# Two graph-attention layers in one program: layer 1 prepared inside layer 0, rows renumbered, opening reordered

## Chip, cores and metric

The kernel runs on one core of a Trainium2 chip. The metric is the device time of one execution in microseconds.

## What is computed

Two layers over 8192 nodes with 128 features and a dense 0/1 adjacency of 8192 x 8192 int32 (268 MB). Cut to what matters:

```python
h = jnp.maximum(_layernorm(x, axis=-1), 0.0)
x = x + gnn0(h, W0, a0, adj)      # layer 0
h = jnp.maximum(_layernorm(x, axis=-1), 0.0)
x = x + gnn1(h, W1, a1, adj)      # layer 1

# in both: h = input @ W ; e = leaky_relu(h @ a_src[:, None] + h @ a_dst[None, :])
#          att = softmax over the neighbours of each row, masked by adj
# layer 0: att below THR is dropped, att *= number of neighbours, elu(h + att @ h)
# layer 1: att @ h
```

## The kernel before

The exponential of the leaky relu is taken apart: for a row i and a column j the weight is proportional to max(r_i, rho_j) times D_j. So a 128 x 1024 tile of weights is one VectorE operation (line 909: maximum of the spread row r with the column rho, times the edge byte), D is folded into h beforehand (`fold`, line 905), and a 129th column of h gives the row sums. A verdict (`path`) says whether the fast path is allowed; a general path stands behind an If and is not run with these inputs.

**Tiling.** The 8192 rows fall into 8 groups of 1024 (`NG`, `G` tiles of 128). For a group, 64 tiles of 128 columns are formed one after the other in a ring of four buffers (`RING`), and TensorE multiplies each with h in 8 products of 128 x 129 (line 916), each of which is two passes; eight accumulators take half of PSUM, and the groups alternate between the halves.

**Edges.** Every group's adjacency is read from memory in two chunks of 32 pieces of 128 x 1024 int32 (0.52 MB). POOL issues a gather for each piece (line 199), with row numbers from the table `piece_rows`, into 6 buffers. ScalarE turns each piece into bytes by a steep sigmoid (line 209, `mask_piece`), in layer 0 with the count of neighbours. VectorE transposes 32 x 32 blocks (line 225, `turn_edges`), 8 transposes per chunk, two of which make an edge block of 8 tiles. The transposes for the next chunk stand at the fixed tiles 15, 17, 19, 24, 25, 27, 29 and 31 of each half group. Two of the 16 chunks are stored in the first pass and reread in layer 1 (`KEPT`), the other 14 are gathered again.

**Stages.** `constants` makes the identity and the index table. Then, for each layer, `prepare` runs in a block of its own: it loads x in 4 parts, takes statistics (line 381), the variance chain, a square root on ScalarE (line 481), the inverse, normalises 64 tiles (line 405), transposes on TensorE (line 523), relu on ScalarE (line 500), product with W and two extra columns (line 531), keeps h (486) and the two extra columns (488), and then finds the extremes (427 to 449), the exponentials (510 to 514), and writes r to memory to read it back spread over all partitions (350, 353, 897). In layer 0 it also masks and turns the first chunk. Then the block of the fast path follows, then the block of the general path. In layer 0 the end of a group (`finish`, lines 1035 to 1068) is spread over the next group's tiles 5, 7, 9, 34 and 36, with the elu on ScalarE (992, 994). The blocks follow each other with a barrier, and each engine reads the verdict at each If.

**Rows.** In the layout before, partition q of a piece holds 32 neighbouring rows in each quarter of the partitions; x and out move in runs of one row, 512 bytes.

Of the kernel before, what the change touches and what calls it, by code (L numbers as in the profile page):

```python
# [13 lines left out]
ALU = mybir.AluOpType  # L14
ACT = mybir.ActivationFunctionType
# [11 lines left out]
FZ = F + 1  # L27
ALPHA = 0.2
# [15 lines left out]
XP = 4  # L44
# [17 lines left out]
KEPT = [0, 1]  # L62
PASSES = list(range(NG * COLS)) + [c for c in range(NG * COLS) if c not in KEPT]
# [14 lines left out]
def kernel_program(nc, x, adj, W0, a0, W1, a1, out):  # L78
# [15 lines left out]
    with ctx:  # L94
# [12 lines left out]
        h_all = sb("h_all", [P, T, FZ])  # L107
# [3 lines left out]
        ones = sb("ones", [P, P])  # L111
        a_three = sb("a_three", [P, 3])
        rows_of = sb("rows_of", [P, BK, P])
# [11 lines left out]
        path = sb("path", [P, 2], I32)  # L125
        path_f = sb("path_f", [P, 2])
# [6 lines left out]
        edges_kept = sb("edges_kept", [P, 1])  # L133
# [10 lines left out]
        x_res = sb("x_res", [P, ACCS, F])  # L144
        h_res = sb("h_res", [P, ACCS, F])
        y = sb("y", [P, F])
        y_exp = sb("y_exp", [P, F])
        rest = sb("rest", [P, F])
        x_out = sb("x_out", [P, ACCS, F])
# [12 lines left out]
        r_mid = nc.dram_tensor("r_mid", [1, N], F32, kind="Internal").ap()  # L162
        d_mid = nc.dram_tensor("d_mid", [1, N], F32, kind="Internal").ap()
# [18 lines left out]
        def rows_in(ap):  # L182
            return ap.rearrange("(b t j) f -> b j t f", b=BK, j=BP)

        def each_quarter():
            return [(b, slice(b * BP, (b + 1) * BP)) for b in range(BK)]
# [16 lines left out]
        def mask_piece(act, n):  # L203
            g, c, h, k, a = piece(n)
            act.wait_ge(adj_in_loaded[n % NA], 16 * (n // NA + 1))
            if n >= PIECES and k == 0 and a == 0:
                act.wait_ge(turned, turn_number(n // PIECES - 1, h, SUBS - 1))
            counted = cnt[g % 2][:, a, 2 * k + h, c:c + 1] if n < NG * COLS * PIECES else None
            nc.scalar.activation(pack_bytes[h][:, k, a], adj_in[n % NA],  # L209
                                 ACT.Sigmoid, bias=half_step[:, 0:1], scale=STEEP,  # L210
                                 accum_out=counted).then_inc(masked, 1)

        def turn_number(turn, h, s):
            return turn * HALVES * SUBS + h * SUBS + s + 1
# [14 lines left out]
        def constants():  # L229
            made = sem("constants_made")  # L230
            with nc.Block() as block:  # L231
                @block.gpsimd
                def _(pool):
                    nc.gpsimd.memset(ident[:], 0.0).then_inc(made, 1)
                    pool.wait_ge(made, 1)
                    nc.gpsimd.affine_select(out=ident[:], in_=ident[:], compare_op=ALU.not_equal, fill=1.0,
# [25 lines left out]
        def prepare(layer, x_in, W_in, a_in):  # L262
# [68 lines left out]
            with nc.Block() as block:  # L331
                @block.sync
                def _(sp):
# [21 lines left out]
                    if first:  # L355
                        sp.wait_ge(h_stored, 16 * Q)
# [973 lines left out]
```

## Time and profile before

| what | us |
|---|---|
| median of 3 runs | 2141.18 (2135.61 to 2146.15) |
| the profiled execution | 2132.47 |
| its span | 2130.70 |
| TensorE busy | 1942.4 (91%) |
| VectorE busy | 1731.3 (81%) |
| ScalarE busy | 1439.2 (68%) |
| bytes read and written | 541.2 and 21.1 MB |

Busy is the time in which an engine executes, and idle time of an engine says something only where another waits for it. The table of windows gives, for a stretch of the span, the busy time of each engine with its number of instructions, then the granted TensorE clock as a share of 2.4 GHz, the busy share of the 16 transfer engines and their rate. A timeline lists instructions in order of time, with equal ones merged (x8), and in brackets the idle time ahead of them and what ended it.

### The profile page before, as it was taken

To read this page: it belongs to the slowest core of one execution; us is meant where nothing else is said; L and a number is where in the kernel's file an instruction comes from. 1 tells how busy PE (TensorE), PEld (TensorE's weight loads), DVE (VectorE), ACT (ScalarE), POOL (GpSimd) and SP (SyncE) were. 2 spreads that over 40 slices of the span, in tenths; PEclk is the share of its full clock that TensorE was granted. 3 is DMA by queue.
4 is the path that set the end of the run, shared out by engine and by line. 5 is a ranking of instruction groups with operands and counts; after the bars stand their busy time and mean duration, and the time that the engine had idled before them with its cause. 6 is when DMAs were issued, how large, how long until landed. Compare 5 with 4: busy or idle time off the path is not lost. (4 is left out here: it accounts for less than half of the span.)

```text
span 2130.7 us, 39108 instructions
## 1 busy us (share of the span) xinstructions
PE 1942.4 (91%) x16852; PEld 1922.7 (90%) x16852; DVE 1731.3 (81%) x1989; ACT 1439.2 (68%) x1661; POOL 1170.9 (55%) x971
## 2 busy tenths in 40 slices
PE   0578999999999999999965799999999999999997
PEld 0478999999998999999965799999999999999997
DVE  4557878888888897798846689888898989898885
ACT  2957878887877887778104356776777777887710
POOL 3426756676766666666000355666767666767600
PEclk9678999999999999999987899999999999999999
DMA  7889979897987979888202877887888989888910
GB/s 198 264 329 360 342 262 332 274 339 262 330 288 264 328 274 311 293 282 274 80 12 81 347 277 251 283 309 276 289 308 296 307 300 326 293 312 277 321 45 12
DMA packets 204539, 565.00 MB, mean 265 GB/s; under 512 B 18880, under 2 KB 76608, under 8 KB 202048
## 3 DMA queue, kind: packets, MB, share of 16 engines
q0 software_dynamic: 138240, 503.38, 67.7%
q1 hardware_dynamic: 66112, 58.99, 8.9%
q8 instruction: 134, 2.20, 0.4%
q14 instruction: 53, 0.43, 0.1%
HBM read 541.20 MB, written 21.10 MB: 264 GB/s over the span
## 5 line engine op out<-in xcount | busy, mean ns | idle before, releaser
L916 PE MATMUL psum<-h_all,arena 128*128 128x129 f32 x16384 | 1862.7, 276 | 50.1 <-DVE arena L909 28.5
L916 PEld LDWEIGHTS psum<-h_all,arena 128*128 128x128 f32 x16384 | 1850.9, 193 | 60.9 <-issue 54.4
L199 POOL DMA_INDIRECT arena<-in_adj_dram,piece_rows x960 | 1161.8, 1210 | 855.9 <-ACT arena L209 478.1
L209 ACT ACTIVATE arena<-arena,half_step 128x1024 uint8<-128x1024 int32 x960 | 1337.2, 1440 | 395.7 <-DMA arena<-in_adj_dram,piece_rows 209.9
L909 DVE SCALAR_TENSOR_TENSOR arena<-arena,rho_col 128x1024 f32<-128x1024 f32 x1024 | 1283.1, 1278 | 264.0 <-PE psum L916 181.2
L225 DVE STREAM_TRANSPOSE arena<-arena 128x1024 f32<-128x1024 f32 x240 | 296.2, 1236 | 26.9 <-ACT arena L209 22.4
L209 ACT ACTIVATION_READ_ACCUMULATOR arena<-arena,half_step 128x1 f32 x512 | 90.9, 177 | 0.0
L992 ACT ACTIVATE arena<-arena 128x1024 f32<-128x1024 f32 x8 | 8.5, 1058 | 112.6 <-DVE arena L1048 109.2
L523 PE MATMUL psum<-ident,arena 128*128 128x128 f32 x128 | 28.0, 360 | 54.7 <-DVE arena L405 54.7
L523 PEld LDWEIGHTS psum<-ident,arena 128*128 128x128 f32 x128 | 21.8, 190 | 56.0 <-DVE arena L405 55.3
L531 PE MATMUL psum<-arena 128*128 128x131 f32 x256 | 48.1, 348 | 23.4 <-ACT arena L500 23.4
L531 PEld LDWEIGHTS psum<-arena 128*128 128x128 f32 x256 | 42.8, 251 | 28.6 <-ACT arena L500 28.4
L381 DVE BATCH_NORM_STATS2 arena<-arena 128x6 f32<-128x128 f32 x128 | 25.5, 278 | 26.4 <-DMA arena<-in_x_dram 23.1
L405 DVE TENSOR_SCALAR arena<-arena 128x128 f32<-128x128 f32 x128 | 33.5, 346 | 0.3
L209 ACT ACT_TABLE_LOAD x13 | 16.7, 1283 | 19.1 <-PEq L231 12.8
L500 ACT ACTIVATE arena<-psum 128x512 f32<-128x512 f32 x32 | 19.4, 608 | 12.6 <-PE psum L523 12.5
L486 ACT ACTIVATE h_all<-psum 128x512 f32<-128x512 f32 x32 | 19.3, 604 | 7.2 <-PE psum L531 6.4
L536 PE MATMUL psum<-ident,arena 128*128 128x128 f32 x2 | 0.9, 473 | 25.2 <-DMA a_three<-in_L_gnn_a_dram 25.2
L536 PEld LDWEIGHTS psum<-ident,arena 128*128 128x128 f32 x2 | 0.4, 180 | 25.3 <-DMA a_three<-in_L_gnn_a_dram 25.3
L481 ACT ACTIVATE arena<-arena 128x16 f32<-128x16 f32 x8 | 1.7, 216 | 31.3 <-DVE arena L390 31.3
L905 DVE TENSOR_TENSOR h_all<-h_all,D_col 128x1024 f32<-128x1024 f32 x16 | 19.5, 1220 | 0.0
L1048 DVE SCALAR_TENSOR_TENSOR arena<-psum,inv,arena 128x128 f32<-128x128 f32 x64 | 17.8, 342 | 0.0
(99 smaller groups left out, 183.4 us busy)
## 6 DMA issues: line engine op xcount, KB each, us to landing
arena<-in_adj_dram,piece_rows POOLq DMA_INDIRECT x960
edgesT<-arena SPq DMA_DIRECT2D x8, 1024.0 KB, 9.1
arena<-edgesT SPq DMA_DIRECT2D x8, 1024.0 KB, 8.7
arena<-r_mid SPq DMA_DIRECT2D x2, 3072.0 KB, 24.4
arena<-in_x_dram SPq DMA_DIRECT2D x16, 256.0 KB, 8.4
h_mid<-h_all SPq DMA_DIRECT2D x16, 256.0 KB
arena<-h_mid SPq DMA_DIRECT2D x8, 512.0 KB
arena<-in_x_dram SPq DMA_DIRECT2D x32, 128.0 KB
```

What stands on the lines that cost most here:

```text
L199: pool.indirect_dma_start(adj_in[n % NA], None, adj_pieces, bass.IndirectOffsetOnAxis(ap=piece_rows[:, column:column + 1], axis=0))\
L209: nc.scalar.activation(pack_bytes[h][:, k, a], adj_in[n % NA], ACT.Sigmoid, bias=half_step[:, 0:1], scale=STEEP, accum_out=counted).then_i ...
L225: nc.vector.transpose(edge_words[:, block % ER, h], pack_words[h][:, s * SBT:(s + 1) * SBT])\
L381: last = nc.vector.bn_stats(st[:, t, :], x_all[:, t, :])
L405: last = nc.vector.tensor_scalar(hn[:, t, :], x_all[:, t, :], mean[:, t:t + 1], rstd[:, t:t + 1], ALU.subtract, ALU.mult)
L486: nc.scalar.activation(h_all[:, tiles, 0:F], h_ps[q % 2][:, :, 0:F], ACT.Identity)\
L500: nc.scalar.activation(hnT[q % 2], hn_ps[q % 2], ACT.Relu, accum_out=hn_sums[:, q:q + 1])\
L523: last = nc.tensor.transpose(hn_ps[q % 2][:, i * P:(i + 1) * P], hn[:, q * QT + i, :], ident[:])
L531: last = nc.tensor.matmul(h_ps[q % 2][:, i, :], hnT[q % 2][:, i * P:(i + 1) * P], W_ext, start=True, stop=True)
L905: nc.vector.tensor_tensor(h_all[:, c, 0:F], h_all[:, c, 0:F], D[:, c].to_broadcast([P, T // FOLDS, F]), ALU.mult).then_inc(h_folded, 1)
L909: return nc.vector.scalar_tensor_tensor(wT.rearrange("p (k n) -> p k n", k=BK), r_of(g), rho_col[:, j:j + 1], edge_bytes[:, (g * NSUB + j ...
L916: last = nc.tensor.matmul(acc_tile(g, k), wT[:, k * P:(k + 1) * P], h_all[:, j, :], start=(j == 0 and k % 2 == 0), stop=(j == T - 1), skip ...
```

## The change

Eight things are changed in one go:

- The blocks become one: `constants`, `prepare`, the two fast paths and the verdict of layer 0 are one program per engine (`sync_fast`, `scalar_fast`, `tensor_fast`, `vector_fast`, `pool_fast`). One verdict is read at the end, and the general program behind it would do both layers again.
- Layer 1's preparation of a group is done inside layer 0 after the group's finish: statistics and variance at tile 37 of the next group, inverse at 44, normalising at 45 and 46 (VectorE), transposes behind tile 49 and products behind tile 53 (TensorE), square root ahead of piece 18, relu ahead of piece 29 and keep behind piece 31 of the next chunk (ScalarE). h of layer 1 goes to `h1_mid` in memory, as h_all is still in use, and is read back after the last sum of layer 0. Only the last group is prepared between the layers.
- Rows are renumbered, so that a partition holds 8 neighbouring rows of x, h and out per group (4 KB runs). The gathers' neighbouring partitions then read rows 32 apart, and the mask stores its bytes with a step of 128 bytes instead of 4.
- The index table is made for the first group first and for the rest behind the 33rd gather.
- In the opening x comes in 8 parts, statistics and root go in two halves, and VectorE instead of ScalarE does the relu and keeps h with its extra columns. Only three of the first chunk's eight transposes stand ahead of the first tile, the others at tiles 1, 3, 5, 9 and 11.
- r of the first group is spread by TensorE: the identity times r (one VectorE operation), then two products with ones into PSUM, from which the first group's tiles are formed. The other 7 groups' r comes through memory as before, in one load.
- d no longer goes through memory in the fast program.
- Several buffers share space.

In the parts below come the mask, the index table and the gathers, `sync_fast`, `scalar_fast`, `tensor_fast` and `vector_fast` in this order. `load_xr(g)` waits for the transposes of group g - 1 on TensorE, and `store_h1(g - 1)` for ScalarE's keep.

```diff
-            nc.scalar.activation(pack_bytes[h][:, k, a], adj_in[n % NA],
+            nc.scalar.activation(pack_bytes[h][:, k, a].rearrange("p (m j) -> p j m", j=BP),
+                                 adj_in[n % NA].rearrange("p (j m) -> p j m", j=BP),
                                  ACT.Sigmoid, bias=half_step[:, 0:1], scale=STEEP,
...
-                                       pattern=[[BP * BK * COLS, T], [N // BK * BK * COLS, BK], [1, COLS]],
-                                       base=b * COLS, channel_multiplier=BK * COLS).then_inc(made, 1)
+                                        pattern=[[N // LC, t1 - t0], [N // LC * LC, BK], [BK, COLS]],
+                                        base=b + (c * CT * P + t0) * (N // LC), channel_multiplier=CT * (N // LC)))
+            indices(0, 0, G)
+            for n in range(len(PASSES) * PIECES):
+                load_piece(pool, n)
+                if n == PIECES:
+                    indices(0, G, CT)
+                    indices(1, 0, CT)
...
+            for g in range(1, NG):
+                load_hr(g)
+                store_x(g - 1)
+                load_xr(g)
+                store_h1(g - 1)
+            sp.wait_ge(h1_stored, 16 * (NG - 1))
+            sp.wait_ge(summed, NG * T)
+            for i in range(NG - 1):
+                sp.dma_start(h_all[:, part_of(1, i), 0:F], h1_mid[i].rearrange("p (t f) -> p t f", f=F))\
+                    .then_inc(h1_loaded, 16)
...
+            for s in range(1, NG * COLS + 1):
+                for i in range(PIECES):
+                    if s % COLS == 0 and s >= 4 and i == 18:
+                        deviation(1, s // COLS - 2, part_of(1, s // COLS - 2))
+                    if s % COLS == 0 and s >= 4 and i == 29:
+                        keep_zT(s // COLS - 2)
+                    mask_piece(act, s * PIECES + i)
+                    if s % COLS == 0 and s >= 4 and i == PIECES - 1:
+                        keep_h(s // COLS - 2)
+                    if s % COLS == 1 and s >= 3 and i == BK * BK:
+                        elu((s - 3) // COLS)
+            elu(NG - 1)
+            deviation(1, NG - 1, part_of(1, NG - 1))
+            keep_zT(NG - 1)
+            keep_h(NG - 1)
+            exps(1)
...
+                        if g >= 1 and j == 49:
+                            turn_z(1, g - 1)
+                        if g >= 1 and j == 53:
+                            products(1, g - 1)
+                for i in range(2):
+                    c = slice(i * 512, (i + 1) * 512)
+                    last = nc.tensor.matmul(r_ps[:, c], ones[:], r_diag[:, c], start=True, stop=True)
...
+            turn_late = {1: TURN_ORDER[3], 3: TURN_ORDER[4], 5: TURN_ORDER[5], 9: TURN_ORDER[6], 11: TURN_ORDER[7]}
+            finish_at = {5: 0, 7: 1, 9: 2, 34: 3, 36: 4, 37: 5, 44: 6, 45: 7, 46: 8}
+            for step in range(9):
+                finish_0(NG - 1, step)
+            extreme_values(1)
+            diagonals(1)
+            dve.wait_ge(exps_ready, 2)
+            dve.wait_ge(h1_loaded, 16 * (NG - 1))
+            dve.wait_ge(h_kept[1], 2 * NG)
+            fold(1, 0)
+            dve.wait_ge(r_spread, 2)
```

## Rows read from the trace of the kernel before

**Rows 1.** The page, costliest groups: busy us, mean ns | idle before, releaser.
```profile
L916 PE MATMUL psum<-h_all,arena 128*128 128x129 f32 x16384 | 1862.7, 276 | 50.1 <-DVE arena L909 28.5
L209 ACT ACTIVATE arena<-arena,half_step 128x1024 uint8<-128x1024 int32 x960 | 1337.2, 1440 | 395.7 <-DMA arena<-in_adj_dram,piece_rows 209.9
...
L992 ACT ACTIVATE arena<-arena 128x1024 f32<-128x1024 f32 x8 | 8.5, 1058 | 112.6 <-DVE arena L1048 109.2
...
L209 ACT ACT_TABLE_LOAD x13 | 16.7, 1283 | 19.1 <-PEq L231 12.8
...
L486 ACT ACTIVATE h_all<-psum 128x512 f32<-128x512 f32 x32 | 19.3, 604 | 7.2 <-PE psum L531 6.4
```

**Rows 2.** Table of windows: us, busy us (instructions) per engine, clock, transfers, GB/s.
```profile
0.00:188.00 188.00, 95.77 (x616) 88.82 (x616) 103.12 (x265) 121.98 (x210) 80.95 (x80) 0.82 0.84 275
160.00:200.00 40.00, 31.79 (x231) 31.43 (x230) 31.10 (x27) 34.09 (x49) 27.94 (x25) 0.83 0.99 354
440.00:640.00 200.00, 198.91 (x1774) 198.34 (x1773) 176.12 (x169) 162.22 (x221) 135.53 (x108) 1.00 0.88 301
1400.00:1800.00 400.00, 396.09 (x3523) 394.20 (x3522) 353.91 (x353) 303.35 (x222) 270.62 (x220) 1.00 0.87 300
```

**Rows 3.** TensorE's timeline in layer 0: start us, us, what [idle before].
```profile
129.98 31.20 PE L916 MATMUL psum<-h_all,arena 128*128 128x129 f32 x256 [9.54 <-DVE arena L909]
...
227.27 0.96 PE L1008 MATMUL psum<-quarter_counts,rows_of 128*128 128x8 f32 x8
...
895.47 2.17 PE L916 MATMUL psum<-h_all,arena 128*128 128x129 f32 x12 [0.71 <-issue]
...
1064.38 0.96 PE L1008 MATMUL psum<-quarter_counts,rows_of 128*128 128x8 f32 x8
```

**Rows 4.** TensorE's timeline between the layers.
```profile
1065.19 34.19 PE L916 MATMUL psum<-h_all,arena 128*128 128x129 f32 x304
...
1139.51 2.01 PE L531 MATMUL psum<-arena 128*128 128x131 f32 x8
...
1169.08 2.22 PE L531 MATMUL psum<-arena 128*128 128x131 f32 x16
...
1187.23 28.04 PE L916 MATMUL psum<-h_all,arena 128*128 128x129 f32 x224 [9.79 <-DVE arena L909]
```

**Rows 5.** VectorE's timeline between the layers.
```profile
1107.04 1.23 DVE L1068 TENSOR_TENSOR arena<-arena 128x1024 f32<-128x1024 f32 x1
...
1126.80 3.19 DVE L381 BATCH_NORM_STATS2 arena<-arena 128x6 f32<-128x128 f32 x16 [3.23 <-DMA arena<-x_mid]
...
1135.23 0.24 DVE L396 RECIPROCAL arena<-arena 128x16 f32<-128x16 f32 x1
...
1136.35 4.20 DVE L405 TENSOR_SCALAR arena<-arena 128x128 f32<-128x128 f32 x16
...
1172.05 0.24 DVE L427 TENSOR_REDUCE arena<-sd_col 128x1 f32<-128x64 f32 x1 [7.39 <-ACT sd_col L488]
...
1174.74 0.25 DVE L449 TENSOR_SCALAR lin<-sd_col,top 128x64 f32<-128x64 f32 x1
...
1185.80 1.28 DVE L909 SCALAR_TENSOR_TENSOR arena<-arena,rho_col 128x1024 f32<-128x1024 f32 x1 [5.25 <-DMA arena<-r_mid]
```

**Rows 6.** Timelines of VectorE and POOL in the opening.
```profile
187.88 1.25 DVE L225 STREAM_TRANSPOSE arena<-arena 128x1024 f32<-128x1024 f32 x1 [4.50 <-issue]
...
13.58 1.12 POOL L199 DMA_INDIRECT arena<-in_adj_dram,piece_rows  x1 [3.27 <-POOLq L231]
```

**Rows 7.** All groups by line and shape, the small ones.
```profile
L244 POOL IOTA piece_rows<- 32x512 int32 x4 | 7.9, 1971 | 0.4
...
L510 ACT ACTIVATE r_col<-lin 128x64 f32<-128x64 f32 x2 | 0.5, 256 | 3.6 <-DVE lin L449 3.6
...
L903 DVE COPY h_all<-D_col 128x64 f32<-128x64 f32 x2 | 0.5, 226 | 4.7 <-issue 3.2 <-PEq L331 1.5
...
L459 DVE COPY edges_kept<-flag 128x1 f32<-128x1 f32 x1 | 0.2, 153 | 0.0
```

More of the change, by code:

```diff
@@ new lines, in kernel_program @@
+        res_loaded = sem(p + "res_loaded")
+        out_ready = sem(p + "out_ready")
+        x_stored = sem(p + "x_stored")
+        out_stored = sem(p + "out_stored")
+        x_all = part(N, N).rearrange("p (t f) -> p t f", f=F)
+        at = 4 * N
+        wTs = [part(at + i * GW, GW) for i in range(RING)]
+        at += RING * GW
+        xr, hr, yy, ye = [part(at + i * GW, GW) for i in range(4)]
+        at += 4 * GW
+        assert at <= 5 * N
+        zTs = [yy, ye]
+        r_diag = hr
@@ new lines, in kernel_program, with tiles, in_tiles, eight @@
+        xo = hr
+        sds = [sd_col, sd_next]
+        mean_cols = hr[:, 0:P]
+        TP = T // XP
+        def tiles(ap):
+            return ap.rearrange("p (t f) -> p t f", t=G)
+        def in_tiles(ap):
+            return ap.rearrange("(c p t) f -> c p t f", c=COLS, p=P)
+        def eight(i):
+            c, t = divmod(i * TP, CT)
+            return c, slice(t, t + TP)
+        def eight_of(ap, i):
+            c, t = eight(i)
+            return in_tiles(ap)[c, :, t, :]
+        def part_of(layer, i):
+            return slice(i * TP, (i + 1) * TP)
@@ L262, in prepare, with general_prepare @@
[L262 removed]
+                    pool_fast(pool)
+        def general_prepare(layer, x_in, W_in, a_in):
             first = layer == 0
[L264 to L265 removed]
+            x_all = weights[0].rearrange("p (t f) -> p t f", f=F)
+            hn = weights[1].rearrange("p (t f) -> p t f", f=F)
             at = 4 * N
@@ L276, in prepare @@
             at += P
-            d_rows, r_rows = [part(at + i * P, P) for i in range(2)]
-            at += 2 * P
+            d_rows = part(at, P)
+            at += P
             mean_cols = part(at, P)
@@ L1111, in weigh_risk, with wait_in, groups_of @@
-        def weigh_risk():
-            ready, counted = sem("risk_counted"), sem("risk_flagged")
-            with nc.Block() as block:
+        def wait_in(eng, sm, it, per_group, value):
+            if value > 0:
+                eng.wait_ge(sm, it * (2 * per_group) + value)
+        def groups_of(eng, groups, group):
+            group(0, 0)
+            group(0, 1)
+            with eng.Fori(0, (groups - 4) // 2) as it:
+                group(it, 2)
+                group(it, 3)
+            group(0, groups - 2)
+            group(0, groups - 1)
@@ L1299, in kernel_program, with _ @@
-        constants()
-        for layer, x_in, W_in, a_in, x_to in ((0, x, W0, a0, x_mid), (1, x_mid, W1, a1, out)):
-            prepare(layer, x_in, W_in, a_in)
-            run_paths(layer, fast_path_0(x_in, x_to) if layer == 0 else fast_path_1(x_in, x_to),
-                      general_path(layer, x_in, x_to))
+                    if_flagged(dve, 3)
+                @block.gpsimd
+                def _(pool):
+                    if_flagged(pool, 4)
+        fast_program()
+        general_program()
```

1445 lines of the change are left out of this document (830 added, 615 removed).

## The prediction

> **What bounds the kernel now.** I read the busy shares first, then the table of windows, then TensorE's timeline, and last the timelines of the engines around each gap in it. TensorE carries the kernel: 16,384 passes in the two aggregations, two for each 128-column product [rows 1]. In the steady stretches it is busy 99% of the time at the full clock, while VectorE stands at 88%, ScalarE at 81% in layer 0 and 76% in layer 1, and the transfers at 0.88 with 301 GB/s [rows 2]. So the cover is thin: nothing else bounds, but three things come within a fifth of it.
>
> The chain of sums is cut in three places. *The opening:* the first sum starts at 129.98 us, and VectorE gets to the second half of the second chunk's transposes only at 187.88 us; up to there the transfers moved 275 GB/s on average, although 354 GB/s is what they reach a little later [rows 2, 3, 6]. *Layer 0 itself:* from the counts' matmul in the first group (227.27) to that in the last (1064.38) seven groups take 837.1 us, 119.6 each. The ideal is 1,024 passes of 0.111 us (304 passes without a break took 34.19 us, less the tail) plus 0.9 for the counts, 114.6; the other 5 us a group are short idles of TensorE whose releaser is "issue" [rows 3, 4]. *Between the layers:* the last sum of layer 0 ends at 1065.19 + 34.19 = 1099.38, the first of layer 1 starts at 1187.23: 87.85 us in which TensorE does almost nothing that it needs all that time for [rows 4].
>
> **The change part by part.** All terms are against the profiled execution (2132.47 us, span 2130.70). The median of the shown runs is 8.7 us above it, which I add at the end.
>
> *Between the layers.* Seven of the eight groups of layer 1's preparation move into layer 0; only the last stays behind the last sum. What is left, in order after 1099.38: the finish of the last group with its elu ends at 1107.04 + 1.23 = 1108.27, as before, 8.9 us. Statistics of 8 tiles, half of 3.19: 1.6. Variance, by the similar chain from 1135.23 to 1136.35: 1.1; square root 0.25; inverse 1.1; normalising 8 tiles, half of 4.20: 2.1 [rows 5]. Eight transposes at the half clock, by eight passes in 2.01: 2.0; the relu, as long as a 1,024-element activation, 1.06 with 0.2 for its sum: 1.25; sixteen passes of the product at the half clock: 4.0; keeping the second half of h: 0.8 [rows 1, 4]. The extremes, from 1172.05 to the end of lin at 1174.99: 2.9; the exponential 0.3; the new diagonals, a 1,024-element VectorE operation: 1.2 [rows 5, 7]. Spreading r by TensorE (four passes of 512 columns, four times the 0.111 us of a 129-column pass, twice that at the half clock): 1.8 to 3.5, I take 2.6; the fold of h runs beside it. From the first forming to the first sum, as now, 1187.23 less 1185.80: 1.4 [rows 4, 5]. Sum 31.5 instead of 87.85: **minus 56** (50 to 60). The price of rereading seven groups of h, 3.7 MB, I put at nothing: at 354 GB/s it is 10.4 us, and the fold that waits for it comes some 27 us after its release; without that cover it would cost what exceeds 27 us. The gathers for layer 1 no longer wait for a block either, but they were not late before.
>
> *What moves into layer 0.* On TensorE, in line: 8 transposes and 16 passes per group. Sixteen passes by themselves take 2.22 us at the full clock, in a stream 0.111 each: 0.9 + 1.8 = 2.7 us, on the path, seven times: **plus 19** (up to 23) [rows 4]. On VectorE: 1.6 + 1.1 + 1.1 + 2.1 = 5.9 us a group; it is busy 88% of 119.6 = 105 us, then 111 of some 122, and it runs up to four tiles (7.1 us) ahead of TensorE, which covers the dense stretch at tiles 34 to 46. Taken as zero; uncovered it would be 41 us. On ScalarE: two more table loads (1.28 each), the root, the relu 1.25 and two keeps of 0.6 + 0.2: 5.6 us a group on top of 81% of 119.6 = 97, so 103 of 122 [rows 1, 2]. It is queued: the masks of the next chunk stand behind its waits for the transposes (tile 49), the products (tile 53) and the store of x; VectorE's transposes wait for those masks, and TensorE at tile 53 now waits for ScalarE's relu. I take **plus 4** (0 to 20) for these. SP issues per group: the h1 store is new (0.5 MB on 35 MB), and x's load now stands behind the store of x and the transposes, 50 tiles before its reader.
>
> *The opening.* The index table is cut to what the first group needs, so that the gathers start at an estimated 5 us instead of 13.58 (3.27 us of that was the wait for the block, 4 times 1.97 the index); the rest of the index follows behind piece 32 on POOL, about another 8 us there, covered by up to six pieces in flight [rows 6, 7]. x and h move in runs of 4 KB rather than 512 bytes; r's first part no longer goes through memory. VectorE takes over relu and keep, so ScalarE's masks are held only at the two roots and the exponentials. Even if VectorE's own opening work, now longer, ended no earlier than its first forming does (129 us), that is not what ends last: tile 25 needs the second chunk, and the bytes up to there are the same, 275 GB/s times 188 us = 51.7 MB [rows 2]. From 5 us on at 301 GB/s (the steady rate) that is 177 us, at 354 it is 151; in the middle, 328, 163. Against 187.88 [rows 6]: **minus 25** (11 to 37).
>
> *Nothing:* the end (one store of out instead of four, one verdict) and layer 1's group loop, whose instructions stay.
>
> *The renumbering* has two prices that no row shows. First, each mask stores its bytes 128 bytes apart instead of 4. The nearest rows: the mask takes 1.44 us where a float activation of equal length takes 1.06, so byte stores 4 apart may already cost 0.38; and the VectorE copy that writes 64 single words 516 bytes apart takes 0.226, some 0.15 of it fixed by the one-word rows, thus about one clock a word [rows 1, 7]. I take 0 (from minus 0.38, worth nothing as ScalarE is not the bound, to plus 0.86: one more clock per element, (1058 - 256)/960 = 0.835 ns each). I stand with the far-strided copy, the only row with one word per large step. Second, a gather's neighbouring partitions read rows 1 MiB apart instead of 32 KiB. No row has that pitch; the gather at 32 KiB reaches 354 GB/s [rows 2]. I take the same rate; the bounds are 0 and a quarter less.
>
> Two rules of the Trainium skill speak against the renumbering. "Advanced Engine Details and Errata", section Memory Cachelines, says that SBUF is organised in 16-byte lines and that an access pattern needs two hits on a line to hide its latency; masks had four and would now have one, so each store would pay, which is rival A. The strided copy above does not bear that out for VectorE. "DMA: Bandwidth & Descriptors", section Latency and other measured facts, gives 207 GB/s at a per-partition row pitch of 512 KiB, 164 at 2 MiB and 214 with a padded pitch; estimated from that, 1 MiB would cost 3% to 23% of the rate, which is rival B. No run here shows either yet.
>
> **The sum.** 2132.5 - 56 + 19 + 4 - 25 = 2074.5, plus 8.7 to the median's level: **2083 us**, 2061 to 2123 by the bounds of the terms. If the "issue" idles of layer 0 shrank too, up to 5 us a group, it could come to 2050.
>
> **The rivals.**
> *A, the masks become the bound.* Place: ScalarE, both layers. Price at the upper end, 64 x 0.86 = 55 us a group: layer 0 at 103 + 55 = 158 instead of 122, eight times 36; layer 1 at 88 + 55 = 143 instead of 116, seven times 27. 2083 + 288 + 189 = about 2560. It begins to count when a mask grows by 0.3 us (19 us of room over 64 masks) and eats the whole gain at 0.41. For it: ScalarE's 81%, and 0.38 us already unexplained in the mask. Against: the strided copy.
> *B, the gather becomes the bound.* A group moves 301 GB/s x 119.6 us; over 122 us that needs about 298 GB/s, so it counts from 16% below 354 and eats the gain at about 288. A quarter less (265) gives 137 instead of 122 in layer 0 and 131 instead of 116 in layer 1: 15 x 8 + 15 x 7 = 225, and the opening's 25: about 2333. For it: 0.88 of the transfers' time is used. Against: the rate fell nowhere in the trace with the changing row offsets of the pieces.
> *C, the moved work is not hidden in layer 0.* All 5.6 us of ScalarE come through to TensorE's tile 53 or to VectorE's transposes, 39 us instead of 4: 2118. For it: the order is fixed by hand and ScalarE is in line with everybody. Still faster, barely.
>
> **How the numbers follow.** Forecast 0.62, C 0.16, A 0.11, B 0.11. Faster and slower are counted from 0.5% (10.7 us), about what a measurement of this kernel can tell from no change. Faster: nearly all of the forecast and most of C, 0.75; same, C's far end and mild forms of A and B, 0.07; slower, A and B, 0.18. The range runs from 2050 to 2170: the forecast, C and the mild forms of A and B, about 8 in 10.
>
> **What would show it.** Interlude: last sum of layer 0 to first of layer 1 about 32 us. Groups of layer 0 at 120 to 125 us. VectorE's last wait in the first group ending near 163 instead of 187.88. The mask at 1.44 us (A: 1.75 or more, ScalarE near 99%) and windows at 354 GB/s when ScalarE catches up (B: a plateau below 298 with the share at 1). If TensorE idles at tile 53 and VectorE at its transposes in each group, it is C. I am wrong if a steady window shows TensorE below 95%.

## The result, and the profile after

| | us |
|---|---|
| after, median of 10 runs | 4765.3 (4763.9 to 4766.2) |
| before, median of 10 runs | 2139.1 |
| ratio, 95% interval | 2.231, 2.224 to 2.237 |
| span of the profiled execution after | 4763.9 |

Ratios here and below compare only executions within 1.5% of the fastest one of their kernel, so that a ratio need not be that of the two medians.

The page of the kernel after: busy times, the chain that ended last by engine and by line, and the costliest groups (busy us, mean ns, then idle before and its releaser). In the rows PE is TensorE, PEld its weight loads, DVE VectorE, ACT ScalarE and POOL GpSimd; the releaser "issue" means that nothing the profile shows ended the idle time. Line 344 is the mask (209 before), 635 the sums (916), 364 VectorE's transposes (225).

```profile
PE 2068.1 (43%) x16858; PEld 2044.7 (43%) x16858; DVE 1737.9 (36%) x2021; ACT 4514.9 (95%) x1593; POOL 1050.0 (22%) x978
...
ACT 90%; issue 5%; PE 4%; DVE 1%; ACTq 0%; DVEq 0%
ACT arena L344 88%; PE psum L635 4%; ACT L344 1%; DVE arena L881 0%; ACT L501 0%; ACT L527 0%; ACT arena L527 0%; DVE arena L364 0%; PE psum L608 0%; ACT arena L505 0%; ACT arena L525 0%; ACT arena L518 0%; ACTq L1015 0%; PE psum L621 0%; DVE h_all L800 0%
...
L344 ACT ACTIVATE arena<-arena,half_step 128x1024 uint8<-128x1024 int32 x960 | 4431.0, 5567 | 21.3 <-DVE arena L364 21.1
L635 PE MATMUL psum<-h_all,arena 128*128 128x129 f32 x16384 | 1980.8, 287 | 2327.1 <-DVE arena L881 2327.1
...
L364 DVE STREAM_TRANSPOSE arena<-arena 128x1024 f32<-128x1024 f32 x240 | 297.1, 1238 | 2366.8 <-ACT arena L344 2366.8
L344 ACT ACTIVATION_READ_ACCUMULATOR arena<-arena,half_step 128x1 f32 x512 | 286.0, 559 | 0.0
```

ScalarE went from 68% to 95%, and the mask of 1440 ns [rows 1] is listed at 5567. Two of them overlap in the record, so their spacing tells the price. ScalarE's timeline in the opening (start us, us):

```profile
29.35 0.51 ACT L344 ACTIVATION_READ_ACCUMULATOR arena<-arena,half_step 128x1 f32 x1
29.37 5.13 ACT L344 ACTIVATE arena<-arena,half_step 128x1024 uint8<-128x1024 int32 x1
33.99 0.52 ACT L344 ACTIVATION_READ_ACCUMULATOR arena<-arena,half_step 128x1 f32 x1
34.01 5.12 ACT L344 ACTIVATE arena<-arena,half_step 128x1024 uint8<-128x1024 int32 x1
```

From 29.37 to 34.01 is 4.64 us a mask, and 960 x 4.64 = 4454 of 4764 us. The busy time, in which overlaps count once, says the same (4431.0 / 960 = 4.62); by it a mask of the kernel before costs 1337.2 / 960 = 1.39 us [rows 1]. The idle times follow in a row: VectorE's transposes wait 2366.8 us for the mask, TensorE 2327.1 us for VectorE's forming. The windows that answer to [rows 2]: ScalarE full, TensorE under half, transfers at 0.38.

```profile
440.00:640.00 200.00, 62.13 (x513) 61.75 (x514) 54.01 (x56) 199.94 (x89) 43.19 (x43) 0.65 0.38 113
1400.00:1800.00 400.00, 189.96 (x1547) 188.92 (x1548) 157.82 (x177) 399.82 (x185) 90.81 (x84) 0.73 0.39 117
```

The steps that don't go through the mask can still be read. TensorE's timeline, with the first sum, which does need masks, and the stretch between the layers [rows 3, 4], and POOL's first gather [rows 6]:

```profile
172.70 7.56 PE L635 MATMUL psum<-h_all,arena 128*128 128x129 f32 x52 [18.26 <-DVE arena L881]
...
2609.52 18.05 PE L635 MATMUL psum<-h_all,arena 128*128 128x129 f32 x160
...
2660.01 10.16 PE L635 MATMUL psum<-h_all,arena 128*128 128x129 f32 x71 [1.26 <-DVE arena L881]
```

```profile
3.39 1.12 POOL L334 DMA_INDIRECT arena<-in_adj_dram,piece_rows  x1 [0.28 <-POOL piece_rows L382]
```

The first sum starts at 172.70 instead of 129.98. Between the layers lie 2660.01 - (2609.52 + 18.05) = 32.4 us instead of 87.85, and the gathers start at 3.39 instead of 13.58.

### The profile page after: what moved, and what is told of

Read it like the earlier page. It is cut to its first block, busy times and chain, and to the rows that moved or that the text cites. A ratio compares the mean times of both kernels' runs of the same rounds, so it can differ in the third digit from the quotient of the medians.

```text
span 4763.9 us, 38885 instructions
## 1 busy us (share of the span) xinstructions
PE 2068.1 (43%) x16858; PEld 2044.7 (43%) x16858; DVE 1737.9 (36%) x2021; ACT 4514.9 (95%) x1593; POOL 1050.0 (22%) x978
## 3 DMA queue, kind: packets, MB, share of 16 engines
q8 instruction: 133, 2.18, 0.2%
## 4 chain that ended last, share of the span: by engine, by line
ACT 90%; issue 5%; PE 4%; DVE 1%; ACTq 0%; DVEq 0%
ACT arena L344 88%; PE psum L635 4%; ACT L344 1%; DVE arena L881 0%; ACT L501 0%; ACT L527 0%; ACT arena L527 0%; DVE arena L364 0%; PE psum L608 0%; ACT arena L505 0%; ACT arena L525 0%; ACT arena L518 0%; ACTq L1015 0%; PE psum L621 0%; DVE h_all L800 0%
## 5 line engine op out<-in xcount | busy, mean ns | idle before, releaser
L344 ACT ACTIVATE arena<-arena,half_step 128x1024 uint8<-128x1024 int32 x960 | 4431.0, 5567 | 21.3 <-DVE arena L364 21.1
L635 PE MATMUL psum<-h_all,arena 128*128 128x129 f32 x16384 | 1980.8, 287 | 2327.1 <-DVE arena L881 2327.1
L635 PEld LDWEIGHTS psum<-h_all,arena 128*128 128x128 f32 x16384 | 1967.3, 203 | 2340.8 <-DVE arena L881 2224.3
L334 POOL DMA_INDIRECT arena<-in_adj_dram,piece_rows x960 | 1040.6, 1084 | 3600.3 <-ACT arena L344 3557.8
L881 DVE SCALAR_TENSOR_TENSOR arena<-arena,rho_col 128x1024 f32<-128x1024 f32 x896 | 1114.5, 1273 | 162.0 <-PE psum L635 157.4
L364 DVE STREAM_TRANSPOSE arena<-arena 128x1024 f32<-128x1024 f32 x240 | 297.1, 1238 | 2366.8 <-ACT arena L344 2366.8
L344 ACT ACTIVATION_READ_ACCUMULATOR arena<-arena,half_step 128x1 f32 x512 | 286.0, 559 | 0.0
L881 DVE SCALAR_TENSOR_TENSOR arena<-psum,rho_col,arena 128x1024 f32<-128x1024 f32 x128 | 159.5, 1271 | 23.5 <-PE psum L635 20.0
L608 PE MATMUL psum<-W_ext,arena 128*128 128x131 f32 x256 | 52.1, 385 | 241.3 <-ACT arena L505 222.0
L608 PEld LDWEIGHTS psum<-W_ext,arena 128*128 128x128 f32 x256 | 48.9, 291 | 244.2 <-ACT arena L505 223.7
L716 DVE TENSOR_SCALAR arena<-arena,mean,rstd 128x128 f32<-128x128 f32 x128 | 34.6, 340 | 0.1
```

The costliest lines, as they stand in the source:

```text
L334: pool.indirect_dma_start(adj_in[n % NA], None, adj_pieces, bass.IndirectOffsetOnAxis(ap=piece_rows[:, column:column + 1], axis=0))\
L344: nc.scalar.activation(pack_bytes[h][:, k, a].rearrange("p (m j) -> p j m", j=BP), adj_in[n % NA].rearrange("p (j m) -> p j m", j=BP), ACT ...
L364: nc.vector.transpose(edge_words[:, block % ER, h], pack_words[h][:, s * SBT:(s + 1) * SBT])\
L608: last = nc.tensor.matmul(h_ps(layer, i, half)[:, t, :], zT[:, b * P:(b + 1) * P], W_exts[layer][:, 0:HZ], start=True, stop=True)
L635: last = nc.tensor.matmul(acc_tile(g, k), wTs[m % RING][:, k * P:(k + 1) * P], h_all[:, j, 0:FZ], start=(j == 0 and k % 2 == 0), stop=(j = ...
L716: last = nc.vector.tensor_scalar(into[:, t, :], source[:, t, :], mean[:, b:b + 1], rstd[:, b:b + 1], ALU.subtract, ALU.mult)
```

## The experiments

Each ratio is against the kernel before on the same chip; its median there was 2183.8 us for runs 1 to 4, 2172.8 for runs 5 to 8 and 2173.2 for runs 9 to 12. Fences of lists have busy us, mean ns | idle before and its releasers; of windows, busy us of PE, PEld, DVE, ACT, POOL, then clock, transfer share and GB/s.

**1. Is the store alone enough?** The kernel before, with nothing changed but the mask's store.

```diff
-            nc.scalar.activation(pack_bytes[h][:, k, a], adj_in[n % NA],
+            nc.scalar.activation(pack_bytes[h][:, k, a].rearrange("p (m j) -> p j m", j=BP),
+                                 adj_in[n % NA].rearrange("p (j m) -> p j m", j=BP),
```

> The kernel before with one thing of the change: the mask stores its bytes 128 apart. Nothing else is touched, so that its edges stand in the wrong order and the output is not the reference's. Theory S: masks 4.6 us, 960 of them 4416 us, and the kernel at 4600 to 4900 us, as slow as the whole change. Rival R: the gathers are as before, so masks 1.44 and the kernel 2139.

4771.9 us in one run. ScalarE's line in the list:

```profile
L209 ACT ACTIVATE arena<-arena,half_step 128x1024 uint8<-128x1024 int32 x960 | 4429.5, 5723 | 16.9 <-DMA arena<-in_adj_dram,piece_rows 16.8
```

The whole change takes 4765: one access pattern in one instruction makes the whole slowdown, without any other part of the change.

**2. What does which step cost?** The kernel before, with a block at its end in which nothing else runs: four activations, or four VectorE operations, of each form on 1,024 elements.

> The kernel before, unchanged, and behind it a block in which nothing else runs: ScalarE does the mask of one piece in twelve forms, four times each (bytes stored 4, 8, 16, 32, 64, 128 bytes apart, bytes dense, int32 read 128 bytes apart, float words stored 4, 16 and 128 bytes apart, 2-byte values 128 bytes apart), then VectorE does the transpose with dense and with 128-byte reads and four copies. Theory S, by lines of 16 bytes: 1.44 us at 4, a rise at 8 (two stores a line), the full 4.6 us from 16 on and flat from there; float words the same from 16 on. Rival T (single bytes are the cost, not the step: each byte is merged into a word): only the byte and 2-byte forms are slow, float words 128 apart stay near 1.1. Rival Q (contention with gathers stretches the masks): in this quiet block all forms take 1.1 to 1.5 us.

The timeline of that block. Lines 1326 to 1331 store bytes with a step of 4, 8, 16, 32, 64 and 128 bytes; 1332 stores them dense; 1333 reads with a step of 128 and stores with 4; 1334 to 1336 store float words dense, at 16 and at 128; 1337 stores two-byte values at 128. On VectorE, 1351 and 1352 copy words dense and at 128, and 1353 and 1354 store bytes at 128 and 4.

```profile
2161.13 5.80 ACT L1326 ACTIVATE arena<-arena,half_step 128x1024 uint8<-128x1024 int32 x4
2166.97 10.36 ACT L1327 ACTIVATE arena<-arena,half_step 128x1024 uint8<-128x1024 int32 x4
2177.36 19.38 ACT L1328 ACTIVATE arena<-arena,half_step 128x1024 uint8<-128x1024 int32 x4
2196.77 18.40 ACT L1329 ACTIVATE arena<-arena,half_step 128x1024 uint8<-128x1024 int32 x4
2215.20 19.04 ACT L1330 ACTIVATE arena<-arena,half_step 128x1024 uint8<-128x1024 int32 x4
2234.27 19.49 ACT L1331 ACTIVATE arena<-arena,half_step 128x1024 uint8<-128x1024 int32 x4
2253.79 4.69 ACT L1332 ACTIVATE arena<-arena,half_step 128x1024 uint8<-128x1024 int32 x4
2258.51 8.26 ACT L1333 ACTIVATE arena<-arena,half_step 128x1024 uint8<-128x1024 int32 x4
2266.80 4.69 ACT L1334 ACTIVATE arena<-arena,half_step 128x1024 f32<-128x1024 int32 x4
2271.52 8.45 ACT L1335 ACTIVATE arena<-arena,half_step 128x1024 f32<-128x1024 int32 x4
2280.01 8.19 ACT L1336 ACTIVATE arena<-arena,half_step 128x1024 f32<-128x1024 int32 x4
2288.23 19.49 ACT L1337 ACTIVATE arena<-arena,half_step 128x1024 bf16<-128x1024 int32 x4
...
2320.60 2.88 DVE L1351 COPY arena<-arena 128x1024 f32<-128x1024 f32 x4
2323.51 4.24 DVE L1352 COPY arena<-arena 128x1024 f32<-128x1024 f32 x4
2327.79 9.89 DVE L1353 CAST arena<-arena 128x1024 uint8<-128x1024 f32 x4
2337.71 3.05 DVE L1354 CAST arena<-arena 128x1024 uint8<-128x1024 f32 x4
```

A quarter of each is one operation. On ScalarE a byte store takes 1.17 us dense, 1.45 at 4 bytes, 2.59 at 8, 4.85 at 16, and no more beyond (32 and 64 bytes gave 4.60 and 4.76). Whole words take only 2.11 at 16 bytes and 2.05 at 128, against 1.17 dense; two-byte values cost as much as bytes, 4.87. So what is dearest is a stream of stores narrower than a word of which no two in a row lie within the same 16 bytes. It is no contention, as nothing else ran. The memory lines of 16 bytes in the Trainium skill ("Advanced Engine Details and Errata", Memory Cachelines) agree with where the price stops rising; but two hits on a line are not yet free here: at 8 bytes there are two, and the store takes 2.59 instead of 1.17.

**3. The reordering on the read side of the mask.** Whole change; the mask reads with the step and stores as before.

```diff
-            nc.scalar.activation(pack_bytes[h][:, k, a].rearrange("p (m j) -> p j m", j=BP),
-                                 adj_in[n % NA].rearrange("p (j m) -> p j m", j=BP),
+            nc.scalar.activation(pack_bytes[h][:, k, a].rearrange("p (m j) -> p m j", j=BP),
+                                 adj_in[n % NA].rearrange("p (j m) -> p m j", j=BP),
```

> The changed kernel with the mask's reordering moved from its store to its read: int32 is read with a step of 128 bytes, bytes are stored 4 apart as in the kernel before. Same output. Theory S (the store of single bytes 128 apart is what makes a mask 4.6 us): the mask is back near 1.44 us and the kernel near the forecast of 2083 us, between 2050 and 2125. Rival P (any step of 128 bytes costs the same, in a read as in a store, so it is the access pattern and not the store): the mask stays at 4 to 5 us and the kernel near 4765. Rival R (the gathers' rows 1 MiB apart, or the transfers they cause, stretch the masks): mask unchanged at 4.6, kernel 4765.

2343.3 us, ratio 1.071 (1.064 to 1.078). ScalarE in the list, and its window:

```profile
L344 ACT ACTIVATE arena<-arena,half_step 128x1024 uint8<-128x1024 int32 x960 | 1981.7, 2260 | 28.1 <-DVE arena L364 21.1 <-DMA arena<-in_adj_dram,piece_rows 6.8
```

```profile
440.00:640.00 200.00, 167.89 (x1419) 167.22 (x1417) 145.44 (x170) 199.88 (x194) 105.11 (x90) 0.91 0.79 245
```

The masks overlap in the record again; by the busy time one costs 1981.7 / 960 = 2.06 us instead of 1.39, as in the quiet block (2.07). These 0.67 us more still make ScalarE the bound of this stretch: 199.88 of 200 us. This is rival A a little below the size that it was priced for (0.86): its own sum with 0.67 gives 2083 + 8 x 24 + 7 x 15 = 2380 us.

**4. The reordering on VectorE's transposes.** Whole change; mask dense in words again, the transposes read with the step (`"p (a j m) -> p m a j"`).

> The changed kernel with the mask stored exactly as before and the reordering moved into VectorE's 32x32 transposes, which then read words 128 bytes apart. Same output. Theory S: masks 1.44 us; the transposes stay near 1.24 us, as the copy with words 516 bytes apart took about a clock a word, and the kernel comes to the forecast without rival A: 2083 us (2050 to 2125). If the transposes pay too, 240 of them at 2.2 us instead of 1.24 add 0.96 x 16 = 15 us of VectorE's work per group, beyond its room of 11: 2100 to 2200. Rival R: masks unchanged at 4.6, kernel 4765.

2442.8 us, ratio 1.107 (1.095 to 1.120). The mask is back at 1435 ns, the transposes take 1998 instead of 1238 (in the quiet block of run 2, 1.93 us instead of 1.27), and TensorE waits for something else:

```profile
L634 PE MATMUL psum<-h_all,arena 128*128 128x129 f32 x16384 | 2044.4, 284 | 235.6 <-issue 191.8 <-DVE arena L880 33.4
...
L363 DVE STREAM_TRANSPOSE arena<-arena 128x1024 f32<-128x1024 f32 x240 | 479.4, 1998 | 23.1 <-ACT arena L344 23.1
```

```profile
1417.00:1451.00 34.00, 11.35 (x34) 8.46 (x34) 3.77 (x4) 28.11 (x22) 22.42 (x23) 0.54 1.02 394
```

In these 34 us the transfers run at 394 GB/s and TensorE gets 34 passes done where 310 would fit. Nothing in the profile releases it ("issue"). That was no theory of mine, and it puts the run beyond the 2100 to 2200 us expected for dearer transposes.

**5, 6 and 7. The pitch of the gathers.** 5 is the whole change with dense masks and transposes (so edges land in other places); 6 is the same with the old index table, 32 KiB between neighbouring partitions instead of 1 MiB; 7 is the kernel before with the new table.

> The changed kernel without the reordering: masks store 4 bytes apart and transposes read dense, as before; gathers still 1 MiB apart. The edges of a piece stand in another order, so the output is not the reference's. It prices all the rest of the change. Theory S (the store was everything): masks 1.44 us and the forecast's other terms hold, a ratio to the kernel before of 2083/2141 = 0.973 (0.955 to 0.995). Rival R2 (with fast masks the gathers 1 MiB apart starve TensorE, which in the run with reordered transposes idled 192 us with releaser issue instead of 20): masks 1.44 us, TensorE's issue idles above 100 us, ratio 1.02 to 1.10.

> As the run before it, and with the index table of the kernel before, so that a gather's neighbouring partitions read rows 32 KiB apart (again not the reference's output). R2: TensorE's issue idles fall to the 20 to 50 us of the kernel before, ratio 0.973 (0.955 to 0.995), clearly below the same kernel with rows 1 MiB apart. Theory S without R2: the same time as with 1 MiB.

> The kernel before with one thing of the change: the index table with neighbouring partitions' rows 1 MiB apart (not the reference's output). R2: TensorE's issue idles grow from 20 to above 100 us and the ratio is 1.04 to 1.12. Rival B as forecast (the gather's rate falls below 298 GB/s, ScalarE waits for pieces): ratio 1.05 or more with TensorE waiting for VectorE instead. Neither: ratio 1.00.

5: 2221.9 us, ratio 1.021 (1.009 to 1.033). 6: 2182.3, ratio 1.003 (0.997 to 1.009). So the pitch costs some 40 us (the two intervals meet at 1.009). But a lower top rate is not seen: a window of 5 shows 406 GB/s at a pitch of 1 MiB, and TensorE at 27 passes.

```profile
1340.00:1350.00 10.00, 5.39 (x27) 3.83 (x26) 3.19 (x3) 10.00 (x9) 7.51 (x8) 0.74 1.02 406
```

The lower rates that the Trainium skill gives for far pitches ("DMA: Bandwidth & Descriptors", Latency and other measured facts) are not seen at this one. Run 7 says little: its misplaced edges tripped the verdict, the general path ran as well (7449 us), and only its first layer can be read: groups of 126.8 us on average against 120.1 in the kernel before (the trace of run 2).

More telling: run 6, with neither the dear store nor the far pitch, was no faster than the kernel before. The expected 58 us were missing in any case.

**8. The whole change without the renumbering.** Old rows, masks and gathers; x and out in quarters as before.

> The whole change but for the renumbering: rows, gathers, masks and transposes as before, with x and out again in 512-byte runs (four transfers per group), all of the new program, its opening and layer 1's preparation inside layer 0. Output is the reference's. Theories S and R2 together: the forecast without rivals A and B, ratio 0.973 (0.955 to 0.995), masks 1.44 us, 32 us between the layers. Rival C (the moved work is not hidden in layer 0): groups of layer 0 at 127 us instead of 122, ratio 0.99 or more. Theory S alone would give the same here and is told apart by the two runs with another index table.

2198.1 us, ratio 1.005 (0.999 to 1.011). Against a trace of the kernel before (the first 2146 us of run 2, on another chip), stretch by stretch, from the counts' matmul of each group and the sums:

| stretch, us | before | 8 | difference |
|---|---|---|---|
| to the counts of group 0 | 228.4 | 219.2 | -9 |
| seven groups of layer 0 | 840.8 | 911.6 | +71 |
| rest of the last group | 35.0 | 39.3 | +4 |
| between the layers | 86.9 | 32.1 | -55 |
| layer 1 | 954.6 | 978.8 | +24 |

These are single executions, and the kernel before has 929 us for layer 1 in the trace ahead of the prediction, so the differences (together +35) are rough; the medians differ by 25 us. The gap closed as forecast, and the sums gave it back: 10 us a group in layer 0, and 24 us in layer 1, whose instructions hardly changed. The 10 us are an average: the seven groups take 120 to 150 us, and the one of 150 (from 219.2 to 369.5) holds none of TensorE's moved work, which starts behind it. TensorE's and VectorE's lists, then the sums of the seven groups alone, in run 8 and in the trace of run 2, and a stretch of layer 1 in windows and in TensorE's timeline:

```profile
L643 PE MATMUL psum<-h_all,arena 128*128 128x129 f32 x16384 | 1933.8, 280 | 93.8 <-issue 59.8 <-DVE arena L889 28.4
...
L889 DVE SCALAR_TENSOR_TENSOR arena<-arena,rho_col 128x1024 f32<-128x1024 f32 x896 | 1124.5, 1280 | 293.5 <-PE psum L643 162.8 <-remote 121.3 <-issue 6.1
```

```profile
L643 PE MATMUL psum<-h_all,arena 128*128 128x129 f32 x7170 | 857.2, 281 | 36.2 <-issue 32.8 <-DVE arena L889 0.5
L916 PE MATMUL psum<-h_all,arena 128*128 128x129 f32 x7170 | 820.6, 277 | 16.0 <-issue 12.0 <-DVE arena L909 2.2
```

```profile
1302.00:1312.00 10.00, 10.00 (x92) 10.00 (x91) 9.57 (x9) 9.68 (x8) 4.90 (x6) 1.00 0.39 116
1312.00:1322.00 10.00, 7.01 (x44) 5.99 (x43) 3.72 (x3) 9.29 (x8) 6.35 (x8) 0.85 1.01 376
1322.00:1332.00 10.00, 8.84 (x40) 7.56 (x40) 3.24 (x3) 9.21 (x8) 7.79 (x8) 0.63 1.00 376
```

```profile
1315.40 0.71 PE L643 MATMUL psum<-h_all,arena 128*128 128x129 f32 x4 [0.44 <-issue]
1316.83 0.71 PE L643 MATMUL psum<-h_all,arena 128*128 128x129 f32 x4 [0.72 <-issue]
1318.26 0.61 PE L643 MATMUL psum<-h_all,arena 128*128 128x129 f32 x4 [0.72 <-issue]
```

While the gathers are slack, 92 passes fit into 10 us. When ScalarE, held up before, catches up mask after mask, each mask frees a buffer, POOL issues a gather at once, the transfers fill up, and TensorE falls to 40 passes, for a while four at a time every 1.43 us. That is about the time of one gather's 0.52 MB at 376 GB/s (1.39 us), not that of a mask (1.31 to 1.33 in this stretch). Then its clock drops too (0.63). TensorE is not alone: VectorE's forming, too, waits 121.3 us in this list for something that the profile doesn't show ("remote"). All 10-us stretches, grouped by transfer rate (number of stretches; mean passes in each):

| GB/s | under 250 | 250 to 310 | 310 to 350 | 350 and more |
|---|---|---|---|---|
| before, layer 0 (the trace ahead of the prediction) | 19; 90.2 | 22; 91.8 | 26; 91.2 | 16; 78.4 |
| before, layer 1 (the same trace) | 20; 92.0 | 30; 91.8 | 20; 90.8 | 22; 88.0 |
| run 8, layer 0 | 24; 89.0 | 25; 90.1 | 27; 80.2 | 14; 69.5 |
| run 8, layer 1 | 34; 91.9 | 29; 91.3 | 21; 86.3 | 13; 59.4 |

Run 8 does not have more stretches at full rate than the kernel before (14 and 13 against 16 and 22); it gets fewer passes done in them. Two theories were left: the moved work itself (rival C), or gathers at full rate, which the moved work only bunches in a worse way.

**9. Without the moved work.** Run 8 with the in-line preparation of groups 0 to 6 taken out of TensorE, VectorE and ScalarE.

```diff
-                        if g >= 1 and j == 49:
-                            turn_z(1, g - 1)
-                        if g >= 1 and j == 53:
-                            products(1, g - 1)
...
-            finish_at = {5: 0, 7: 1, 9: 2, 34: 3, 36: 4, 37: 5, 44: 6, 45: 7, 46: 8}
+            finish_at = {5: 0, 7: 1, 9: 2, 34: 3, 36: 4}
```

> The version with the old rows (the whole change but the renumbering), with layer 1's preparation of groups 0 to 6 left out of layer 0 on TensorE, VectorE and ScalarE and its store of h left out; layer 1 then works on layer 0's h for these groups, so the output is not the reference's. Groups of layer 0 took 130.2 us there and 120.1 in the kernel before on the same kind of chip. Theory 'moved work' (rival C): the in-line steps and the waits of ScalarE and TensorE for them are the 10 us, so the groups come back to 120 to 122 and the time to about 2198 - 7 x 9 = 2135. Theory 'full-rate gathers' (TensorE runs short of instructions while gathers move 350 GB/s and more, as the 10-us stretches of the traces suggest): the steps matter only because they bunch the masks; without them some bunching is left (the transposes' order and the finish stay), groups of 123 to 128, layer 1 unchanged at about 979 us, time 2150 to 2185.

Its runs spread from 2121.6 to 2229.6 (median 2164.4), too wide for an interval. The one trace: groups of 122 to 131, 124.9 on average, layer 1 at 978 us, TensorE's issue idles 57.2. With the moved work gone, half of the 10 us a group and all of layer 1's loss are still there in it.

**10. Half of the gathers.** Run 8 with every second gather left out.

```diff
         def load_piece(pool, n):
+            if n >= NA and n % 2 == 1:
+                return
...
-            act.wait_ge(adj_in_loaded[n % NA], 16 * (n // NA + 1))
+            act.wait_ge(adj_in_loaded[n % NA], 16 * (n // NA + 1) if n % 2 == 0 else 16)
```

> The version with the old rows, with every second gather left out after the first six; the masks then read an old piece in its place, so the output is not the reference's; its verdict is set to zero. All instructions of TensorE, VectorE and ScalarE stay but one. Theory 'full-rate gathers': no stretch has the transfers at 350 GB/s any more, TensorE's idles with releaser issue (59.8 us) fall below 20 and VectorE's waits with an unseen releaser (151.1 us) below 60; groups of layer 0 at 118 to 121, layer 1 at 925 to 935 us instead of 979, time 2050 to 2090, which is what the sum ahead gave. Theory 'moved work': what the steps cost on ScalarE and TensorE stays, groups near 130, time 2180 to 2200. A third, that ScalarE's bursts of masks (1.43 us each) hold TensorE up by themselves: the bursts stay, so issue stays near 60 us and groups near 130.

2033.0 us, ratio 0.935 (0.929 to 0.940), lower than the 2050 to 2090 expected. The list and a window:

```profile
L645 PE MATMUL psum<-h_all,arena 128*128 128x129 f32 x16384 | 1843.5, 276 | 24.7 <-DVE arena L892 24.7
```

```profile
440.00:640.00 200.00, 200.00 (x1793) 200.00 (x1793) 180.60 (x196) 161.82 (x234) 65.48 (x52) 1.00 0.50 157
```

TensorE's issue idles are gone, all of them, and so are VectorE's "remote" waits, though ScalarE masks as before, in bursts too. Its timeline in layer 1:

```profile
1254.17 41.73 ACT L349 ACTIVATE arena<-arena,half_step 128x1024 uint8<-128x1024 int32 x32 [12.04 <-DVE arena L368]
```

Beside these 32 masks in a row TensorE does 92 passes in each of the ten-us stretches from 1250 to 1300, so the masks' bursts by themselves don't hold it up. Groups of layer 0 take 117.9, six times in a row to 0.1 us, layer 1 920.9. The group ahead of these six holds none of TensorE's moved work and takes 115.2, close to the ideal of 114.6; so the moved work costs 117.9 - 115.2 = 2.7 us a group in line, and no more. The run takes away at once half of the transfers, of POOL's issuing and of the reading from memory; which of them matters it doesn't say.

**11 and 12. Pacing the gathers.** A small iota on POOL behind each gather, with a wait for it; 11 is run 8 with it, 12 the kernel before.

```diff
                 .then_inc(adj_in_loaded[n % NA], 16)
+            nc.gpsimd.iota(spacer[0:BP, :], pattern=[[1, 32]], base=0, channel_multiplier=0).then_inc(spaced, 1)
+            pool.wait_ge(spaced, n + 1)
```

> The version with the old rows, with a small iota of 32 partitions by 32 on GpSimd behind every gather and a wait for it, about 0.2 to 0.35 us, so that gathers come at most about every 1.6 us (328 GB/s) instead of 1.28 to 1.43. Correct output. Theory 'full-rate gathers': fewer stretches over 350 GB/s, issue idles of TensorE at 20 to 40 us instead of 59.8, groups of layer 0 at 123 to 127, time 2110 to 2170: a gain over the kernel before (2172 on such a chip). Theory 'moved work': ScalarE cannot catch up any more after its waits, groups of 132 or more, time 2200 to 2260.

> The kernel before with the same iota and wait behind every gather. Theory 'full-rate gathers': the kernel before has such stretches too, though fewer (16 of 83 ten-us stretches of layer 0 over 350 GB/s, with 73 to 82 passes instead of 91), so it gains 10 to 30 us: ratio 0.985 to 0.995. If those idles have another cause: no gain, 1.00 to 1.01, as the gathers only come later.

11: 2116.4 us, ratio 0.972 (0.965 to 0.979): faster than both kernels. 12: 2140.9, ratio 0.985 (0.979 to 0.991), a gain of 1.5%. The lists of 11 and of 12:

```profile
L648 PE MATMUL psum<-h_all,arena 128*128 128x129 f32 x16384 | 1873.3, 277 | 58.3 <-DVE arena L894 40.3
...
L343 POOL IOTA spacer<- 32x32 int32 x960 | 162.9, 170 | 11.4
```

```profile
L921 PE MATMUL psum<-h_all,arena 128*128 128x129 f32 x16384 | 1863.1, 277 | 59.5 <-DVE arena L914 42.9
```

0.17 us of idle work per gather takes TensorE's issue idles from 59.8 to 15.4 us in 11, and in layer 0, from 260 us on, two of 82 ten-us stretches are left at 350 GB/s or more. The price: ScalarE waits 285.0 us for pieces instead of 124.8. Between 12 and 11, both paced and on one chip, the change without the renumbering is worth 24.5 us; by stretches as in the table above: -12, +12, +12, -54, +17, together -25.

## Why the prediction was wrong

**The step that failed** is the price of the renumbered store: "I take 0 ... I stand with the far-strided copy, the only row with one word per large step". That row was of another engine and of whole words; run 2 shows that VectorE pays 1.06 us for such a copy of 1,024 words (0.72 dense) and ScalarE 4.87 for 1,024 bytes. The upper bound failed as well: "plus 0.86: one more clock per element" should have been 4.64 - 1.39 = 3.25 us, and in a quiet block 4.87 - 1.45 = 3.42. So a term taken as 0 cost 960 x 3.25 = 3120 us of ScalarE's time. Rival A named the mechanism, the place and the point from which it decides (0.3 us, or 0.41 for the whole gain), and run 3, at +0.67 a mask, lost as it says there. Its price was too small by a factor of nearly four, hence 2560 instead of 4765; with 3.25 its own sum gives 2083 + 8 x 189 + 7 x 180 = 4855. It was given a chance of only 0.11. A bound must come from the same engine and the same width of element, or be wide.

**Between the layers**, minus 56: 32.4 us left after, 32.1 to 32.5 in runs 8, 10 and 11, against 31.5 forecast. That term was right.

**TensorE in line**, 2.7 us a group: 2.7 in run 10. Right as well.

**The opening**, minus 25: the gathers start earlier than I estimated (3.39 against 5) and the first sum comes 25 us sooner in 11 than in 12 (104.9 and 130.3), but at the counts of group 0 only 12 are left. The forecast went by bytes alone up to there. The sums that start earlier now run beside the opening's gathers at full rate, which may cost them what the rest of this part describes. That isn't shown: with half the gathers (run 10) the counts come at 204.1, but there half of the bytes are missing too.

**The waits in layer 0**, plus 4, and "layer 1's group loop, whose instructions stay", at nothing: the term that was missing. Run 8 had +71 and +24; of the 71 some 19 + 4 were forecast, the rest was not. I read the 5 us that a group takes beyond the ideal as short issue idles, a given of the stream, and noted that they might shrink. In the trace that I read, the sums of the seven groups have 14.4 us of issue idles, 2.1 a group; the rest is in passes that take longer. Run 10 shows that both hang on the gathers, as its group without moved work is 0.6 us above the ideal. Why run 8 has more of both is argued: in it ScalarE waits longer for the transposes (215.6 us instead of 184.9) and less for pieces (124.8 instead of 213.2), so that more of its masks, and of the gathers that they release, may come in bursts.

**Rival B**, the rate at a far pitch: a top rate of 406 GB/s shows no such fall. The pitch still cost 40 us in run 5 against run 6; by which way is open.

**Rival C**, the moved work not hidden: run 9 and run 10 part it. In line it costs 2.7 us a group. Of the other 7 of run 8's 10, 3 are issue idles (32.8 instead of 12.0 us in seven groups), and the rest is in the sums' own passes, which are busy for 857.2 us instead of 820.6, at a mean clock of 0.96 instead of 0.99. By run 10 neither comes without the gathers.

The lower end of the forecast's sum, 2061, is 2063 by its own terms; nothing hangs on it.

**What stays open** is why TensorE stands still. That its own instructions come late is argued, not shown: they are read by the same 16 transfer engines (2.18 MB in 133 packets in the profile after), and the idle times end with nothing that the profile shows. The Trainium skill says that a transfer engine goes round its queues packet by packet ("DMA: Bandwidth & Descriptors", Queues, rings and completion order), so that an instruction packet would wait behind the gathers' packets; no run here separates that from the memory's or POOL's share in a gather. For it speaks that VectorE stands for something unseen as well. Nor does the rate alone decide: the kernel before has 22 stretches of layer 1 at 350 GB/s or more with 88.0 passes on average, and one at 393 GB/s with all its passes.

```profile
1237.00:1247.00 10.00, 10.00 (x92) 10.00 (x91) 8.43 (x7) 8.97 (x7) 6.50 (x6) 1.00 1.03 393
```

Not tried: the renumbered rows with a pace, or a longer or shorter pace.

## What to carry to other kernels

Price a changed access pattern on its own engine with its own element width before anything else: a rearranged view on an instruction that runs 960 times can outweigh everything around it. When time is taken out of a gap and the total doesn't move, look at the neighbours by transfer rate; idle times of TensorE that end with "issue" while the transfers are full are not free. Slowing the prefetch by 0.17 us a gather was worth 1.5% to the kernel before, and without it the shorter schedule gained nothing. Here a queue that was allowed to catch up at full speed cost the sums more than it gained.

## What the runs showed of the hardware

A ScalarE store of 1,024 bytes in each partition: 1.17 us dense, 1.45 at a step of 4, 2.59 at 8, 4.85 at 16, 4.87 at 128; two-byte values at 128 the same 4.87, words 2.05; reading words at 128 with byte stores at 4, 2.07. VectorE: bytes 0.76 at 4 and 2.47 at 128, words 0.72 dense and 1.06 at 128. And in some stretches, not in all, with the transfers over 350 GB/s TensorE got less than half of its passes done (40 and 27 of 92 in 10 us). Halving the gathers undid that entirely, and 0.17 us of pause per gather mostly.
